# Top-2 mixture of experts: tokens sorted by expert through DRAM in place of every expert on every token

### What does this kernel compute?

```python
x = L0_attn_x                                   # (16, 256, 128)
xn = _layernorm(x, axis=-1)
x = x + _L0_attn_ref(xn, ...) + _L0_ffn_ref(xn, w_router, w1, w3, w2, sw1, sw3, sw2)

def _L0_ffn_ref(x, w_router, w1, w3, w2, sw1, sw3, sw2):
    # w1, w3: (8, 128, 256), w2: (8, 256, 128)
    xf = x.reshape(b * s, d)
    probs = jax.nn.softmax(xf @ w_router, axis=-1)
    top_vals, top_idx = jax.lax.top_k(probs, TOP_K)          # TOP_K = 2
    gates = top_vals / jnp.sum(top_vals, axis=-1, keepdims=True)
    onehot = jax.nn.one_hot(top_idx, N_EXPERTS, dtype=xf.dtype)
    cw = jnp.einsum('tk,tke->te', gates, onehot)
    h1 = jnp.einsum('td,edh->eth', xf, w1)
    h3 = jnp.einsum('td,edh->eth', xf, w3)
    y = jnp.einsum('eth,ehd->etd', jax.nn.silu(h1) * h3, w2)
    out = jnp.einsum('etd,te->td', y, cw)
    out = out + jax.nn.silu(xf @ sw1) * (xf @ sw3) @ sw2
    return out.reshape(b, s, d)

def _L0_attn_ref(x, ...):                       # 16 heads, low-rank queries and keys, rotary parts
    ...
    a1 = _attn(q, k1, v1, causal=True)
    a2 = _attn(q, ks, vs, causal=False)         # on the 32 tokens of highest score
    a3 = _attn(q, kw, vw, causal=True)
    out = g[:, 0] * a1 + g[:, 1] * a2 + g[:, 2] * a3
    return out.transpose(0, 2, 1, 3).reshape(B, T, N_HEAD * V_HEAD) @ w_proj
```

### What was edited?

The first stage is taken apart. Its eight blocks now run the front work and the shared expert alone. From the rank of the experts each token gets two places in a table sorted by expert; GpSimd scatters the normalised rows to xs_d in DRAM with indirect transfers (64, and 8 that write zeros behind each expert's last row). A table made on the chip then says for each of 71 tiles of 128 rows where it starts and which expert it has. A loop, unrolled 71 times, loads a tile from an address in a register, transposes it, splits it, multiplies it with the weights of the expert in a register, and stores the result to ys_d. Here the weights are the moving operand of `up`, so the hidden rows have to be transposed ahead of `down`. Choosing the 32 tokens of each batch and preparing the attention's weights lie between the tiles. The second stage gathers each token's two rows on GpSimd, multiplies them by the gates and adds them to res. Between the two stages every semaphore of the first is cleared.

```diff
+TOP = 2
+REG = B * NT + 1
+TILES = TOP * B * NT
+NTILE = TILES + NE - 1
+SLOTS = (NE * REG + NTILE - TILES) * P
+PACK = 7
+NPACK = -(-NTILE // PACK)
+LAG = 9
+CHOOSE = ((1, 3, 5), 8, 12, 16, 20, 24)
+WEIGHTS = 40
...
+                for f in range(NBLK):
+                    if f + 1 < NBLK:
+                        store_x(f + 1)
+                    store_n(f)
+                    store_acc(f)
+                    if f + XB < NBLK:
+                        load_x(f + XB)
...
+                sp.wait_ge(s["xs_out"], 16 * (2 * NBLK * BT + NE))
+                sp.wait_ge(s["zero_out"], 16 * (NTILE - TILES))
+                sp.wait_ge(s["table_ready"], 1)
+                for i in range(NTILE + LAG):
+                    if i < NTILE:
+                        at = sp.value_load(table[0:1, i:i + 1], min_val=0, max_val=NE * REG + NTILE - TILES - 1)
+                        if i >= RING:
+                            sp.wait_ge(s["tx_ps"], i - RING + 1)
+                        sp.dma_start(xin[:, i % RING, :], xs_v[bass.ds(at, 1)].rearrange("n p c -> p (n c)")).then_inc(tile_in[i % RING], 16)
+                    if i >= LAG:
+                        j = i - LAG
+                        sp.wait_ge(s["ty_ready"], j + 1)
+                        sp.dma_start(ys_v[j], ty[:, j % RING, :]).then_inc(ty_out[j % RING], 16)
...
+                nc.gpsimd.memset(zero[:, :], 0.0).then_inc(s["zero_set"], 1)
+                rounding(0)
+                for f in range(NBLK):
+                    rounding(f + 1)
+                    pool.wait_ge(s["slot_ready"], f + 1)
+                    for t in range(BT):
+                        for j in range(2):
+                            nc.gpsimd.indirect_dma_start(xs_d[:, :], bass.IndirectOffsetOnAxis(ap=slot[:, j, tok(f, t):tok(f, t) + 1], axis=0),
+                                                         xn_all[:, tok(f, t), :], None).then_inc(s["xs_out"], 16)
                 pool.wait_ge(s["w_lo"], E1)
+                pool.wait_ge(s["pad_ready"], 1)
+                pool.wait_ge(s["zero_set"], 1)
+                for e in range(NE):
+                    nc.gpsimd.indirect_dma_start(xs_d[:, :], bass.IndirectOffsetOnAxis(ap=pad_at[:, e:e + 1], axis=0),
+                                                 zero[:, :], None).then_inc(s["xs_out"], 16)
...
+                for f in range(NBLK):
+                    small(f)
+                    if f:
+                        nc.scalar.preload_act_table_set("natural_log_exp_and_others")
+                    small_exps(f)
+                    if f + 2 < NBLK:
+                        norm_rstd(f + 2)
+                    if f + 1 < NBLK:
+                        split_x(f + 1)
+                    silus(f, 0)
+                    split_n(f)
+                    silus(f, 1)
+                    rounded(f + 1)
...
+                for i in range(-3, NTILE):
+                    if 0 <= i + 1 < NTILE:
+                        tile_silu(i + 1)
+                    if i + 3 < NTILE:
+                        tile_round(i + 3)
+                    if i >= 0:
+                        tile_turned(i)
...
+                def pick(f):
+                    nc.vector.tensor_scalar(picked[:, :, :], rank[:, :, :], 1.5, None, ALU.is_lt).then_inc(s["picked_ready"], 1)
+                    nc.vector.tensor_tensor(first2[:, :, tok(f), :].rearrange("p j t e -> p j (t e)"),
+                                            rank[:, :, :].rearrange("p t e -> p (t e)").unsqueeze(1).to_broadcast([P, 2, BT * NE]),
+                                            cst("jsel").unsqueeze(2).to_broadcast([P, 2, BT * NE]), ALU.is_equal).then_inc(s["rchain"], 1)
+                    dve.wait_ge(s["picked_ready"], f + 1)
+                    nc.vector.tensor_reduce(added[:, :], picked[:, :, :].rearrange("p t e -> p e t"), X, ALU.add).then_inc(s["rchain"], 1)
+                    dve.wait_ge(s["rchain"], f * 17 + 10)
+                    nc.vector.tensor_tensor(run[(f + 1) % 2][:, :], run[f % 2][:, :], added[:, :], ALU.add).then_inc(s["run_ready"], 1)
+                    chain(f, 11, nc.vector.tensor_tensor(gpart[:, :, :, :].rearrange("p j t e -> p j (t e)"), first2[:, :, tok(f), :].rearrange("p j t e -> p j (t e)"),
+                                                         rp[:, :, :].rearrange("p t e -> p (t e)").unsqueeze(1).to_broadcast([P, 2, BT * NE]), ALU.mult))
+                    chain(f, 12, nc.vector.tensor_reduce(gval[:, :, :], gpart[:, :, :, :], X, ALU.add))
+                    chain(f, 13, nc.vector.tensor_tensor(rs2[:, :], gval[:, 0, :], gval[:, 1, :], ALU.add))
+                    chain(f, 14, nc.vector.reciprocal(rr2[:, :], rs2[:, :]))
+                    nc.vector.tensor_tensor(gk[:, :, tok(f)], gval[:, :, :], rr2[:, :].unsqueeze(1).to_broadcast([P, 2, BT]), ALU.mult)
+                def slots(f):
+                    dve.wait_ge(s["pos_ps"], f + 1)
+                    chain(f, 15, nc.vector.tensor_tensor(place_e[:, :, :], ppos, cst("ebase").unsqueeze(1).to_broadcast([P, BT, NE]), ALU.add))
+                    chain(f, 16, nc.vector.tensor_tensor(spart[:, :, :, :].rearrange("p j t e -> p j (t e)"), first2[:, :, tok(f), :].rearrange("p j t e -> p j (t e)"),
+                                                         place_e[:, :, :].rearrange("p t e -> p (t e)").unsqueeze(1).to_broadcast([P, 2, BT * NE]), ALU.mult))
+                    chain(f, 17, nc.vector.tensor_reduce(spos[:, :, tok(f)], spart[:, :, :, :], X, ALU.add))
+                    nc.vector.tensor_copy(slot[:, :, tok(f)], spos[:, :, tok(f)]).then_inc(s["slot_ready"], 1)
...
+                for f in range(NBLK):
+                    small_parts(f)
+                    if f + 1 < NBLK:
+                        norm_apply(f + 1)
+                    if f + 2 < NBLK:
+                        norm_stats(f + 2)
+                    small_norms(f)
+                    router(f)
+                    if f + 1 < NBLK:
+                        x_lo(f + 1)
+                    hidden(f, 0)
+                    pick(f)
+                    hidden(f, 1)
+                    n_lo(f)
+                    slots(f)
+                    accumulate(f)
...
+                def tile_rest(i):
+                    dve.wait_ge(s["txh_ready"], i + 1)
+                    nc.vector.tensor_tensor(txhl[:, i % RING, 1, :], ptile,
+                                            txhl[:, i % RING, 0, :].bitcast(F32), ALU.subtract).then_inc(s["txl_ready"], 1)
+                def tile_hidden(i):
+                    dve.wait_ge(s["tsil_ready"], i + 1)
+                    if i >= 2:
+                        dve.wait_ge(s["thT_ps"], i - 1)
+                    nc.vector.tensor_tensor(thid[:, i % 2, :], ph[:, i % 2, HID:2 * HID], tsil[:, i % 2, :], ALU.mult).then_inc(s["thid_ready"], 1)
+                def tile_out(i):
+                    dve.wait_ge(s["ty_ps"], i + 1)
+                    if i >= RING:
+                        dve.wait_ge(ty_out[i % RING], 16 * (i // RING))
+                    nc.vector.tensor_copy(ty[:, i % RING, :], pout).then_inc(s["ty_ready"], 1)
+                for i in range(-3, NTILE + 1):
+                    if 0 <= i + 1 < NTILE:
+                        tile_hidden(i + 1)
+                    if i + 3 < NTILE:
+                        tile_rest(i + 3)
+                    if i >= 1:
+                        tile_out(i - 1)
...
-                def body(j, last):
-                    for par in range(2):
-                        k = j * 2 + par
-                        front = not (last and par)
-                        f = k + 1
-                        for e in range(E1):
-                            up(k, e, par)
-                            if e:
-                                down(k, e - 1, par)
-                            if not front:
-                                choose(e)
-                            if front and e == 1:
-                                x_transposes(f)
-                            if front and e == 3:
-                                small(f)
-                        if front:
-                            n_transposes(f)
-                        down(k, E1 - 1, par)
-                        if not front:
-                            choose_transposes()
...
+                for f in range(NBLK):
+                    if f + 1 < NBLK:
+                        x_transposes(f + 1)
+                    if f == 0:
+                        pe.wait_ge(s["w_lo"], 1)
+                    up(f, 0)
+                    n_transposes(f)
+                    up(f, 1)
+                    if f + 1 < NBLK:
+                        small(f + 1)
+                    positions(f)
+                    if f == 0:
+                        pe.wait_ge(s["w2_in"], 16)
+                    down(f)
...
+                def tile_turn(i):
+                    pe.wait_ge(tile_in[i % RING], 16 * (i // RING + 1))
+                    if i:
+                        pe.wait_ge(s["txl_ready"], i)
```

(205 more changed lines are left out.)

585 lines of the change are left out of this document (271 added, 314 removed).

### What does the profiler show before the change?

How to read it: one execution, slowest core, us unless ns; L and a number is a source line. 1 busy time by engine, 2 the same in 40 slices (tenths; PEclk the granted TensorE clock), 3 DMA queues, 4 the chain that set the end, 5 groups by cost and what they waited for, 6 DMA issues and landing times.

```text
span 1572.3 us, 42336 instructions
## 1 busy us (share of the span) xinstructions
PE 1480.4 (94%) x13034; PEld 1185.4 (75%) x13034; DVE 1259.7 (80%) x4401; ACT 921.8 (59%) x2313; POOL 603.2 (38%) x1000
## 2 busy tenths in 40 slices
PE   4999999999689999999999999999999999999997
PEld 3888888888467777777777777777777777777775
DVE  5675657666578888988888898988888898888883
ACT  4444434443456666666666676666666666666664
POOL 4100000002335544554445444544455455544543
PEclk9999999999899999999999999999999999999999
DMA  6301111110411000010101001010100001010100
GB/s 176 92 28 44 44 44 30 37 38 1 111 47 29 21 22 27 11 36 3 34 10 29 19 18 34 5 34 3 34 18 21 26 12 36 3 34 7 32 12 5
DMA packets 81518, 49.90 MB, mean 32 GB/s; under 512 B 26960, under 2 KB 74448, under 8 KB 81456
## 3 DMA queue, kind: packets, MB, share of 16 engines
q1 hardware_dynamic: 81456, 49.17, 11.3%
HBM read 30.91 MB, written 17.83 MB: 31 GB/s over the span
## 4 chain that ended last, share of the span: by engine, by line
PE 30%; DVE 23%; ACT 11%; issue 10%; DVEq 1%; SPq 0%; POOL 0%; ACTq 0%; DMA 0%; POOLq 0%
PE av L1132 6%; ACT qt L1305 5%; PE pj L979 5%; DVE junk L1463 5%; DVE qt L1425 5%; DVE kw L1430 5%; PE dn L1132 4%; PE sc L1105 3%; PE mx L1148 2%; DVE qb L1420 2%; ACT vw L1265 2%; PE mx L1091 2%; PE sc L1106 1%; PE mx L1055 1%; ACT rden L1288 1%
## 5 line engine op out<-in xcount | busy, mean ns | idle before, releaser
L1625 POOL TENSOR_SCALAR_AFFINE_SELECT prob<-prob 128x256 f32<-128x256 f32 x512 | 229.6, 472 | 434.8 <-ACT prob L1310 434.8
L1463 DVE CUSTOM_DVE_ANT_0 junk<-mx,const 128x128 bf16<-128x128 f32 (+1 forms) x1024 | 303.4, 353 | 15.8 <-PE mx L1056 15.1
L1310 ACT ACTIVATE prob<-sc 128x384 f32<-128x384 f32 x512 | 235.3, 485 | 104.2 <-PE sc L1106 100.9
L694 PE MATMUL ph<-xhl,w 128*128 128x512 f32 x864 | 226.6, 412 | 8.3 <-DVE hid L524 8.0
L379 ACT ACTIVATE silu<-ph 128x512 f32<-128x512 f32 x144 | 85.3, 597 | 200.1 <-PE ph L694 199.9
L1305 ACT COPY qt<-mx 32x256 f32<-32x256 f32 x256 | 92.8, 362 | 184.5 <-PE mx L1091 179.9
L694 PEld LDWEIGHTS ph<-xhl,w 128*128 128x128 f32 x864 | 161.8, 194 | 46.4 <-DVE hid L524 11.2
L1105 PE MATMUL sc<-qt,k 128*128 128x256 f32 x512 | 164.6, 403 | 16.0 <-ACT prob L1310 14.4
L524 DVE TENSOR_TENSOR hid<-ph,silu 128x512 f32<-128x512 f32 x144 | 97.0, 689 | 86.3 <-ACT silu L379 84.9
L1617 POOL TENSOR_TENSOR tok_k<-rcos_k,rsin_k 128x256 f32<-128x256 f32 x128 | 118.4, 946 | 103.4 <-DVE rsin_k L1406 103.4
L1105 PE MATMUL sc<-qt,kw 128*128 128x256 f32 x512 | 156.7, 388 | 0.0
(11 more groups left out here) (191 smaller groups left out, 3403.6 us busy)
## 6 DMA issues: line engine op xcount, KB each, us to landing
xt_d<-xhl SPq DMA_DIRECT2D x16, 256.0 KB, 2.5
nt_d<-nhl SPq DMA_DIRECT2D x16, 256.0 KB, 2.6
a_nt<-nt_d SPq DMA_DIRECT2D x16, 256.0 KB, 2.7
a_nk<-nt_d SPq DMA_DIRECT2D x16, 256.0 KB, 2.6
a_xt<-xt_d SPq DMA_DIRECT2D x16, 256.0 KB, 2.7
vc<-vs_d SPq DMA_DIRECT2D x256, 4.0 KB, 1.5
ks_d<-s_kt SPq DMA_DIRECT2D x16, 192.0 KB, 2.4
ks<-ks_d SPq DMA_DIRECT2D x64, 48.0 KB, 1.8
```

What stands on the lines that cost most here:

```text
L694: last = nc.tensor.matmul(ph[:, 2 * c + j, :], w[wi], x[xi], start=(n == 0), stop=(n == 2))
L1310: nc.scalar.activation(prob[g % 2][:, i, j, :], sc[:, j, 0:TQ], ACT.Exp, scale=SCALE).then_inc(s["exp_done"], 1)
L1463: nc.vector.tensor_tensor_reduce(out=junk[:, n, 0:width], in0=bank[:, at:at + width], in1=cst("mask")[:, T - width:T], scale=1.0, scalar=- ...
L1625: ins = nc.gpsimd.affine_select(out=at[j], in_=at[j], compare_op=ALU.is_ge, fill=0.0, base=0, pattern=[[0, 2], [1, P]], channel_multiplier=-1)
```

### How long did it take before?

| | |
|---|---|
| median of 3 runs | 1574.94 us (1572.92 to 1574.96) |
| the profiled execution's own time | 1574.02 us, span 1572.3 us |
| busy: TensorE, VectorE, ScalarE, GpSimd | 94%, 80%, 59%, 38% |
| mean granted TensorE clock | 0.989 |
| DMA | 49.90 MB, mean 32 GB/s |
| first instruction of `attend` on TensorE | 396.03 us |

### What was predicted before the run?

TensorE was taken to bound the kernel, first in the expert loop, then in attention. Attention starting at 340 instead of 396 us gains 56 us, less 36 us given back: likeliest 1555 us, range 1485 to 1640.

### What happened to the run time?

Faster: a run takes 1.7% less time than it did.

The changed kernel took 1546.22 us (median of 4 runs, 1544.62 to 1550.25) against 1574.68 us for the kernel before in the same comparison: ratio 0.9825, 95% interval 0.9805 to 0.9846. It is faster by 28.5 us. The profiled execution has a span of 1543.3 us (before 1572.3 us).

A forecast was written before the change was run, and what follows sets the result against it.

The forecast's parts named there:

- About 320 us of work: Old expert loop, 45 to 400 us: taking eight of nine experts out removes about 320 us of TensorE's work.
- The first stage, forecast at 340 us: Blocks, gap, tiles and drain together: attention would start at 340 instead of 396 us, 56 us gained.
- The blocks were forecast to end at 161 us: Front of the first stage: 13 us plus eight blocks of 18.5 us each, waits included, gives 161 us.
- VectorE becomes the limit: In the eight blocks, with nothing left to hide it: some fifty VectorE operations per block make 15 us.
- The gap before the first tile: Between blocks and tiles: last scatters, pads, the table and the first load take some 20 us.
- A tile was put at 2.05 us: Tile loop: products and three transposes make 1.5 us on TensorE, with waits 2.05 us, times 74 is 152 us.
- Drain and clearing: End of the first stage: draining and clearing semaphores take 7 us.
- The attention, forecast to grow by 36 us: Second stage: added GpSimd work overruns its 1.6 us gap before the last mask and delays matmuls; 36 us subtracted.
- The two terms: Attention: expert-row products and sums, about 3.3 us, overrun by 1.7 us, 15 times; two 1.2 us gathers, a little, 32 times.
- The way to the slower side: Indirect transfers hold GpSimd 2 us, tiles take 2.8 us: attention at 400 us or later, kernel about 1640 us; slower 0.42.

### Why was the prediction right?

**Main cause.** The kernel became 28.5 us faster (1574.7 to 1546.2 us) because the first stage lost 55.9 us (396.0 to 340.1 us) and the attention gave back 26.9 us (1176.3 to 1203.2 us). The first stage is shorter because a quarter of the routed rows is left to compute: 71 tiles and the blocks with the shared expert stand where eight blocks with nine experts each kept TensorE busy for 361 of 370 us; the tiles took 129 us. With the 71 tiles run twice the kernel took 1662.8 us (one run), 1.64 us more per tile, and was slower than the kernel before. So it is the number of rows that gains, not the new order of the stage. A tile of 128 rows is dearer in the new form: before, a block took 45.3 us (seven blocks between the sums that end the first at 75.3 us and the eighth at 392.6 us), front work with it, which by nine experts and four times 128 rows is 1.26 us for 128 rows of one expert. The products of 128 rows are as many as before, so by subtraction most of the difference is what a tile's three transposes add; no run shows this by itself.

**Where the gain went.** About 320 us of work left the old loop (an estimate: eight ninths of those 361 us), as the prediction said, and the first stage got 56 us shorter. The tiles took 129 us back. The blocks' front work, which used to lie under the experts, now takes 157 us together with the shared expert. A gap of 32 us for the last scatters and the first loads follows, and 9 us for the change of stage with its last stores and its clearing of semaphores (2 us before).

**The first stage, forecast at 340 us, measured 340.1 us.** That the sum came out so close was luck: its errors cancelled, 9, 12 and 2 us too little against 23 too much.

- The blocks were forecast to end at 161 us and ended at 170. The step that failed is "VectorE becomes the limit": VectorE was busy 96 of 157 us. A block is a chain through TensorE, ScalarE and VectorE. TensorE waits in it, its granted clock falls to 0.77 on average, and its products get longer. With matmuls of no use put into its waits the clock was 1.00, a block 18.0 instead of 19.8 us, and the kernel 1537.8 us. The low clock is one part of a block's length; what the rest of the chain costs link by link stays open. The Trainium skill, "TensorE: Matmul & The Clock Gate", section "Part 1: The HAM clock gate (the "warmup" mystery)", says that the clock follows how busy the engine has been lately; the trace agrees, with 0.74 from 60 to 120 us and 1.00 with the fillers.
- The gap before the first tile was put at 20 us and measured 32.4. What was missed is the order on the sync queue, which issued ten loads of attention weights before the first tile and waited for a memset on GpSimd before them. With the tiles first, the first tile came 9.8 us earlier and the kernel took 1535.3 us. Most of the other 22 us are sixteen indirect transfers, one every 1.27 us.
- A tile was put at 2.05 us, 1.5 us of TensorE's work and the rest waits; it took 1.74 us (128.7 over 74). The work was put too low: it counted two instructions into py of 0.12 us for a tile, where the trace has four, since each product is recorded as two; with the tiles run twice, and TensorE 97% busy, a tile took 1.64 us. The waits were put far too high. TensorE was busy 119.6 of 128.7 us at a clock of 0.98, so the loop is nearly bound by its matmuls.
- Drain and clearing were put at 7 us and measured 8.8.

**The attention, forecast to grow by 36 us, grew by 26.9 us, for the reason given.** GpSimd had 1.63 us to spare ahead of the last mask of a step; products, sums and gathers placed there overran it, and TensorE waited for the mask. With the same work moved behind the rotary sums the attention took 1176.9 us, as before the change, and the kernel 1520.3 us: the whole loss was order, not work and not traffic. The two terms were mis-sized. Products and sums take 2.6 us, not 3.3 (the 512-wide product took 1.03 us), and cost 9.8 us in all instead of 25. An indirect transfer, put at 1.2 us, holds GpSimd for 0.97 us and the next one starts 0.30 us after it; the pairs cost 16.2 us in all, not 11.

**The way to the slower side**, held for almost as likely (0.42 against 0.53), needed 2 us for an indirect transfer and 2.8 us for a tile at a lower clock. Neither came: 1.27 us from one transfer to the next, and the tiles kept the clock.

### What carries over to other kernels?

Work that is taken out from under other work uncovers it: before counting the products saved, add up what they used to hide. Here the eight blocks take 157 us without the eight experts, where a ninth of the old loop was about 40 us. On an engine that takes its instructions in the order of the program, new work belongs where that engine idles and nothing behind it is awaited soon; the same gathers and sums cost 26.9 us ahead of a mask and 0.6 us behind the rotary sums. The same holds for a queue: loads that are needed late stood ahead of the first tile and cost 9.8 us. The three repairs (the order on GpSimd, the order on the sync queue, the clock in the blocks) were run one at a time and not together.

Sorting pays by the number of rows. At 1.64 us a tile, 17 more tiles would use up the 28.5 us gained: 88 tiles, a third of the 256 that eight experts on every token amount to. This is an estimate, without the scatters and gathers that more rows would need. The price of a tile alone, 1.64 against 1.26 us in the dense loop, would put that point at about three quarters; the sorting and the front work that it uncovers bring it down to a third.

### What did the runs show of the hardware?

Each indirect transfer of 128 rows of 512 bytes held GpSimd for 0.97 us (0.94 to 1.03 for the gathers), with 0.30 us before the next, and its bytes landed 2.2 us (scatters) or 2.6 us (gathers) after issue. The Trainium skill, "DMA: Bandwidth & Descriptors", section "Anatomy of one DMA — SWDGE (gpsimd) path", calls descriptor generation small and variable within the about 2 us of setup and completion of a transfer that GpSimd issues. The landing times are near that, but what decided here was the 0.97 us in which GpSimd was held, and no run shows what these consist of.

Loading a tile from an address in a register, and taking a matmul's moving operand at an expert in a register, did not show as a cost: 64 KB loads landed after 1.8 us, and with the tiles run twice TensorE was busy 97% with such products. No run compares them with fixed addresses.
